# A gather-and-scatter graph layer: groups of three and three gathered tiles in place of four and three

### What is the reference?

```python
h = jnp.maximum(_layernorm(x, axis=-1), 0.0)             # x: 12500 x 48
x_i, x_j = h[dst], h[src]                                # 400000 edges, sorted by dst
tmp = jnp.concatenate([x_i, x_j, edge_attr], axis=1)     # edge_attr: 400000 x 32
hid = jax.nn.relu(tmp @ W1 + b1)                         # 128 hidden
msg = hid @ W2 + b2                                      # 48
out = x + jax.ops.segment_sum(msg, dst, num_segments=12500)
```

### What does the change do?

Every gathered group has three tiles; before, groups of four and of three took turns. A cycle thus has 24 gathered tiles and 4 picked ones, and there are 109 cycles in place of 95. The gathered groups after the last cycle's eight are 2 in place of 4, and the edges are padded with 5 empty tiles in place of 3. The picked groups go from 94 to 108, the indirect gathers of this part from 2688 to 2634, the gathered groups from 768 to 878. The rest of the diff writes the same layout for any list of group sizes; the buffer of destinations is cut to the size that each slot uses.

```diff
-STEP_TILES = (4, 3)
-TWO_STEPS = sum(STEP_TILES)
-LEAD_TILES = LEAD // 2 * TWO_STEPS
-GATHER_TILES = PERIOD // 2 * TWO_STEPS
+STEP_TILES = (3, 3)
+ROUND = len(STEP_TILES)
+ROUND_TILES = sum(STEP_TILES)
+LEAD_TILES = LEAD // ROUND * ROUND_TILES
+GATHER_TILES = PERIOD // ROUND * ROUND_TILES
 CYCLE_TILES = GATHER_TILES + TILES
-CYCLES = 95
-EXTRA = 4
-EXTRA_TILES = EXTRA // 2 * TWO_STEPS
-PAD_TILES = 3
+CYCLES = 109
+EXTRA = 2
+EXTRA_TILES = EXTRA // ROUND * ROUND_TILES
+PAD_TILES = 5
...
-        dst_bc = nodes[e_row:e_row + WIN, win_at:win_at + SLOTS * e_cols].rearrange("p (s c) -> p s c", s=SLOTS)
+        slot_cols = [STEP_TILES[u % ROUND] * P for u in range(SLOTS)]
+        slot_at = [win_at + sum(slot_cols[0:u]) for u in range(SLOTS)]
+        dst_bc = [nodes[e_row:e_row + WIN, slot_at[u]:slot_at[u] + slot_cols[u]] for u in range(SLOTS)]
...
         def step_tiles(k):
-            return STEP_TILES[k % 2]
+            return STEP_TILES[k % ROUND]
```

More of the change, by code:

```diff
@@ L159, in gnn @@
         win_at = 2 * half_stage
-        dst_bc = nodes[e_row:e_row + WIN, win_at:win_at + SLOTS * e_cols].rearrange("p (s c) -> p s c", s=SLOTS)
-        first_node = nodes[e_row:e_row + WIN, win_at + SLOTS * e_cols:win_at + SLOTS * e_cols + groups]
-        bc_at = win_at + SLOTS * e_cols + groups
+        slot_cols = [STEP_TILES[u % ROUND] * P for u in range(SLOTS)]
+        slot_at = [win_at + sum(slot_cols[0:u]) for u in range(SLOTS)]
+        dst_bc = [nodes[e_row:e_row + WIN, slot_at[u]:slot_at[u] + slot_cols[u]] for u in range(SLOTS)]
+        first_at = win_at + sum(slot_cols)
+        first_node = nodes[e_row:e_row + WIN, first_at:first_at + groups]
+        bc_at = first_at + groups
         base_bc = nodes[:, bc_at:bc_at + groups]
@@ L286, in step_tiles @@
         def step_tiles(k):
-            return STEP_TILES[k % 2]
+            return STEP_TILES[k % ROUND]
         def within(k):
-            return k // 2 * TWO_STEPS + k % 2 * STEP_TILES[0]
+            return k // ROUND * ROUND_TILES + sum(STEP_TILES[0:k % ROUND])
         def tile_of(k, it):
@@ L300, in p_tile @@
             return early_tiles + LEAD_TILES + GATHER_TILES + (c + it) * CYCLE_TILES
-        kinds = 8
+        kinds = 2 + 3 * ROUND
         def by_kind(rows):
@@ L306, in by_kind @@
             c = b + (cycles - 1) * CYCLE_TILES
-            first, n = STEP_TILES[0], CYCLE_TILES
             early = rows[:, 0:a].rearrange("p (g t) -> p g t", t=TILES)
[L309 to L314, removed]
+            lead = rows[:, a:b].rearrange("p (j t) -> p j t", t=ROUND_TILES)
+            whole = rows[:, b:c].rearrange("p (c t) -> p c t", t=CYCLE_TILES)
+            steps = whole[:, :, 0:GATHER_TILES].rearrange("p c (j t) -> p c j t", t=ROUND_TILES)
+            last = rows[:, c:c + GATHER_TILES + EXTRA_TILES].rearrange("p (j t) -> p j t", t=ROUND_TILES)
+            ends = [(sum(STEP_TILES[0:h]), sum(STEP_TILES[0:h + 1])) for h in range(ROUND)]
+            return ([early, whole[:, :, GATHER_TILES:]] + [lead[:, :, t0:t1] for t0, t1 in ends]
+                    + [steps[:, :, :, t0:t1] for t0, t1 in ends] + [last[:, :, t0:t1] for t0, t1 in ends])
         def bases_by_kind(row):
@@ L318, in bases_by_kind @@
             c = b + (cycles - 1) * (PERIOD + 1)
-            lead = row[:, a:b].rearrange("p (j h) -> p j h", h=2)
+            lead = row[:, a:b].rearrange("p (j h) -> p j h", h=ROUND)
             whole = row[:, b:c].rearrange("p (c g) -> p c g", g=PERIOD + 1)
[L321 to L324, removed]
+            steps = whole[:, :, 0:PERIOD].rearrange("p c (j h) -> p c j h", h=ROUND)
+            last = row[:, c:groups].rearrange("p (j h) -> p j h", h=ROUND)
+            return ([row[:, 0:a], whole[:, :, PERIOD]] + [lead[:, :, h] for h in range(ROUND)]
+                    + [steps[:, :, :, h] for h in range(ROUND)] + [last[:, :, h] for h in range(ROUND)])
         def fills(k, it):
@@ L369, in load_edges @@
                 cols = step_tiles(k) * P
-                sp.dma_start(dst_bc[:, u, 0:cols], dst_flat[:, ds(tile_of(k, it) * P, cols)].partition_broadcast(WIN)
+                sp.dma_start(dst_bc[u], dst_flat[:, ds(tile_of(k, it) * P, cols)].partition_broadcast(WIN)
                              ).then_inc(dst_loaded[u], 16)
@@ L991, in make_hot_t @@
                 cols = step_tiles(k) * P
-                nc.vector.tensor_scalar(lhs[0:WIN, u, 0:cols], dst_bc[:, u, 0:cols], first_node[:, ds(g, 1)], None,
+                nc.vector.tensor_scalar(lhs[0:WIN, u, 0:cols], dst_bc[u], first_node[:, ds(g, 1)], None,
                                         ALU.is_equal, ALU.add, accum_out=deg[:, u:u + 1]).then_inc(hott_ready, 1)
```

### What did one profiled run look like?

The page is one execution under the profiler, slowest core; times in us unless marked ns, Lnnn a source line. Parts: engine busy times, 40 slices in busy tenths (PEclk is TensorE's granted clock), DMA queues, the critical chain, the costliest instruction groups (busy, mean ns, idle before and its releaser), DMA issues.

```text
span 4774.3 us, 95161 instructions
## 1 busy us (share of the span) xinstructions
PE 3927.4 (82%) x21992; PEld 3397.9 (71%) x21992; DVE 2554.6 (54%) x5906; ACT 2043.4 (43%) x7414; POOL 2613.2 (55%) x2766
## 2 busy tenths in 40 slices
PE   3788888888888888888888888888888888888887
PEld 3677777777777777777777777777777777777776
DVE  3655555565555555555555555555555555555553
ACT  2444444444444444444444444444444444444443
POOL 5455555555555555555555555555555555555555
PEclk9988888888888888888888888888888888888886
DMA  4522222222222222222222222222222222222223
GB/s 146 142 80 72 75 78 79 78 78 75 76 77 76 78 74 75 76 78 76 76 75 74 77 77 77 76 76 73 77 74 77 75 77 73 78 75 79 74 79 81
DMA packets 286658, 380.47 MB, mean 80 GB/s; under 512 B 90916, under 2 KB 190549, under 8 KB 285542
## 3 DMA queue, kind: packets, MB, share of 16 engines
q0 software_dynamic: 88064, 177.91, 14.7%
q1 hardware_dynamic: 198342, 201.58, 14.6%
q10 hardware_dynamic: 208, 0.49, 0.1%
HBM read 362.58 MB, written 17.04 MB: 80 GB/s over the span
## 4 chain that ended last, share of the span: by engine, by line
another core or an unknown queue 30%; issue 19%; DVE 18%; PE 14%; DVEq 11%; SPq 4%; ACT 4%; DMA 1%; ACTq 0%
PE ps L1310 6%; DVEq L1004 5%; DVE lhs L992 5%; PE ps L1286 3%; PE ps L1294 3%; DVE gath L1001 2%; DVE work L1047 2%; DVE onehot L979 2%; DVE p_hot L1025 2%; ACT work L674 2%; DVE nodes L1014 2%; SPq L411 1%; SPq L412 1%; DVEq L1093 1%
## 5 line engine op out<-in xcount | busy, mean ns | idle before, releaser
L535 POOL DMA_INDIRECT gath<-b_table,idx x2688 | 2549.3, 948 | 2127.3 <-ACT idx L639 1294.6
L1310 PE MATMUL ps<-h_tab,p_hot 128*128 128x480 f32 (+1 forms) x6768 | 1944.0, 431 | 259.5 <-issue 255.7
L1310 PEld LDWEIGHTS ps<-h_tab,p_hot 128*128 128x128 f32 x6768 | 1449.9, 226 | 467.6 <-issue 344.3
L674 ACT ACTIVATE work<-ps,work 128x80 f32<-128x80 f32 x4136 | 1039.1, 408 | 1675.3 <-remote 1458.2
L1286 PE MATMUL ps<-rhs,lhs 96*128 96x128 f32 x5376 | 906.6, 316 | 270.1 <-DVE gath L1001 124.3
L1286 PEld LDWEIGHTS ps<-rhs,lhs 96*128 96x128 f32 x5376 | 785.3, 219 | 403.1 <-issue 331.8
L1014 DVE TENSOR_TENSOR nodes<-ps,nodes 48x48 f32 x768 | 153.7, 200 | 1611.5 <-remote 1490.1
L1294 PE MATMUL ps<-onehot,gath 128*128 128x48 f32 x5376 | 799.6, 295 | 88.4 <-ACT gath L655 75.0
L1294 PEld LDWEIGHTS ps<-onehot,gath 128*128 128x128 f32 x5376 | 783.1, 221 | 109.1 <-ACT gath L655 95.0
L1025 DVE TENSOR_TENSOR p_hot<-work,ps 128x1152 fp32r<-128x1152 f32 x376 | 506.6, 1347 | 57.7 <-PE ps L1310 34.0
L992 DVE TENSOR_SCALAR_CACHE_REDUCE lhs<-nodes 48x512 f32<-48x512 f32 (+1 forms) x768 | 520.0, 677 | 32.0 <-issue 5.7
(11 more groups left out here) (128 smaller groups left out, 1640.8 us busy)
## 6 DMA issues: line engine op xcount, KB each, us to landing
nodes<-dst_row SPq DMA_DIRECT2D x494, 96.0 KB
gath<-b_table,idx POOLq DMA_INDIRECT x2688
nodes<-dst_row SPq DMA_DIRECT2D x384, 72.0 KB
lhs<-in_edge_t SPq DMA_DIRECT2D x384, 64.0 KB
work<-key_row SPq DMA_DIRECT2D x94, 256.0 KB
lhs<-in_edge_t SPq DMA_DIRECT2D x384, 48.0 KB
rhs<-a_table SPq DMA_DIRECT2D x768, 24.0 KB
work<-in_edge_t SPq DMA_DIRECT2D x220, 32.0 KB
```

The lines of the kernel that those rows point to most:

```text
L535: pool.indirect_dma_start(gath[:, u, t, :], None, b_table, bass.IndirectOffsetOnAxis(ap=idx[:, u, t:t + 1], axis=0)).then_inc(gathered[u], 16)
L674: m = nc.scalar.activation(p_sel[:, t % 2, :, at_j], ps_run[:, q, j * words:(j + 1) * words], ACT.Copy, scale=p_mask[:, at_j, t:t + 1])
L1310: mm = nc.tensor.matmul(ps_run[:, q, 0:m * words].rearrange("p (j w) -> p j w", j=m), p_hot[:, t % 2, i, :], h_tab[:, first:first + BLOCKS ...
```

### How fast was the old version?

| what | value |
|---|---|
| time, median of 3 | 3472.74 us (3472.23 to 3473.97) |
| span of the profiled execution | 4774.3 us |
| TensorE busy | 3927.4 us, 82% |
| GpSimd busy | 2613.2 us, 55% |
| VectorE busy | 2554.6 us, 54% |
| ScalarE busy | 2043.4 us, 43% |
| granted TensorE clock in most slices | 0.8 of full speed |

### Faster or slower?

The edit cost 0.72% of the run time.

The changed kernel takes 3498.57 us (median of 4 runs, 3496.37 to 3499.56) against 3472.8 us of the kernel before measured with it: a ratio of 1.0072, 95% interval 1.006 to 1.0084. The kernel is slower by 0.7%, about 26 us. The forecast was 3660 us, between 3540 and 3770 us; the direction held, the size did not.

A forecast was written before the change was run, and what follows sets the result against it. The prediction took TensorE to bound the changed kernel: 109 cycles near 32 us, between 30.5 and 33.1 us, plus 167 us outside them gave 3660 us, between 3540 and 3770 us, with a chance of 0.90 for slower.

The forecast's parts named there:

- the 1.7 us that four tiles fewer take from TensorE's cycle: TensorE, changed kernel: four gathered tiles fewer at 0.43 us each shorten its cycle by 1.7 us.
- a shade over the cycle: GpSimd, kernel before: 28 gathers at 0.95 us plus 0.30 us gap make 35.0 us, against a 34.8 us cycle.
- 1.23 us: GpSimd's cost per gather, from 3306 us over 2688 gathers in the kernel before.
- a cycle near 32 us: Changed kernel: the expected length of one repeated cycle, set by TensorE.
- a floor of 30.5 us: TensorE's cycle after the change if not full before: 16.4 + 24 x 0.43 + about 3.7 us at full clock.
- a full TensorE at 33.1 us: TensorE's cycle after the change if it was already full before; 109 cycles plus 167 us give 3775 us.
- put at 167 us: Time outside the cycles: 154 us before the first gather and 13 us after the last.
- 34.6 us of work a cycle: TensorE, kernel before: busy 40.7 us of a 48.5 us profiled cycle at clock 0.85, taken to full clock.
- the engines' order leaves less slack and the floor is not reached: Changed kernel: VectorE, at about 25 of 31 us a cycle, was to keep TensorE above 30.5 us.
- its sum of 3490 us: Whole time of the changed kernel if TensorE's cycle were 30.5 us.
- The rival named: GpSimd alone paced the kernel and TensorE follows in its idle time, ending at 3406 us; chance of faster 0.06.
- the 66 us that fewer gathers would have saved: GpSimd alone, changed kernel: 54 gathers fewer at 1.23 us each save 66 us.

### Why was the prediction right in direction and wrong in size?

The main cause: before, GpSimd paced the kernel by its indirect gathers; after, TensorE does by its matmuls, and the time that the one engine set and the time that the other sets lie within 1%. An undisturbed trace of the kernel before has 2688 gathers starting every 1.251 us with about 3 us of other waits in all: 95 us before the first, 3362 us of gathers and 11 us behind the last = 3468 us, while TensorE idles 6.6% of the steady part. After the change TensorE is busy for 999.82 us of 1000 in its matmul rows; the wait that is left ahead of z, seen in its weight loads, is 25 us of 3000. GpSimd's 24 gathers of a cycle, 24 x 1.25 = 30.0 us, now wait for a cycle of 30.79 us (32.72 us in the first fifteen, which also carry the groups of the first 64 tiles, and mostly 30.48 us after them). The trade by the spans: TensorE's busy time grows from 3227.4 to 3432.2 us, +204.8 us, and its idle time shrinks from 240.7 to 64.4 us, -176.3 us; the sum is the +28.5 us between the two spans. By the cycle it is 109 x 30.79 against 95 x 34.99 us, 3356 against 3324 us.

Four kernels show it. Taking one matmul of nine from each picked run left the kernel before at 3469.4 against 3469.0 us, and brought the changed kernel down from 1.0072 to 0.9903 of the kernel before, where GpSimd's 30.0 us a cycle held it from the sixteenth cycle on. Leaving out 382 gathers brought the kernel before down to 3228.9 us, to the point where TensorE was full at 32.45 us a cycle; leaving out 437 gathers of the changed kernel brought 14 us of their 546, 5 of which lie between the two measurements of the kernel before.

Point by point:

- The direction, and TensorE as the limit after the change, were right. So was the 1.7 us that four tiles fewer take from TensorE's cycle: 32.45 - 30.79 = 1.66 us. Gathers at 0.95 us and a gap of 0.30 us, 35.0 us for the 28 of a cycle, were right: the undisturbed cycle is 34.99 us. The prediction wrote this down as "a shade over the cycle" and put 1.23 us in its place, because it took the first gather to start at 154 us as in the trace that it had. It starts at 95 us, and with 1.25 us the sum closes to within a few us. A sum that explains the whole time by one engine alone was at hand and was given the rank of one of two.
- The step that failed: "a cycle near 32 us" for the changed kernel, set between a floor of 30.5 us and a full TensorE at 33.1 us. The cycle measured 30.79 us. Over 109 cycles the 1.21 us are 132 us of the 161 us by which the forecast missed; 24 us more are the time outside the cycles, put at 167 us and measured at about 143, and 5 us are rounding.
- Behind the 33.1 us stood the belief that TensorE might already be full, from busy time times mean clock: 0.84 of 48.5 us at 0.85, 34.6 us of work a cycle. The work of the old cycle is 32.45 us on average and 32.03 us in the steady part, where the share was read. Three things can be read in the disturbed trace. The 48.5 us are a mean over all cycles, while the stretch from which the share was read has 47.8 us (20 cycles from 2036.75 to 2992.75 us), which makes 34.1 us. TensorE's clock was lower while it worked than while it stood still: in steps of 1 us it averages 0.84 under the matmuls and 0.92 in the gaps, so the mean clock of all time counts too much, and the product falls to 33.7 us. The last 1.7 us down to 32.03 us are not accounted for. In part they may be how waiting matmuls are drawn: one that stands alone takes 0.34 us (at 2428.88 us), nine in a row 1.90 us, 0.21 us each.
- The floor put together from single steps at full clock was good, and it was set aside with "the engines' order leaves less slack and the floor is not reached". Its 30.5 us are the steady cycle of 30.48 us; VectorE was busy for 806 us of 1000, and what TensorE still waited for it ahead of z came to at most 25 us of 3000. That its sum of 3490 us lies only 9 us under the measured 3498.57 us is in part luck: it left out that the first fifteen cycles take 2.24 us more each, 34 us, and had the time outside the cycles 24 us too long. With that time as measured the same floor would have given 3467 us, under the kernel before, so its place on the slower side was luck too.
- The rival named, GpSimd alone pacing both kernels and an end at 3406 us, had the kernel before right and the changed one wrong. TensorE could follow in its idle time only down to 30.79 us a cycle, so of the 66 us that fewer gathers would have saved nothing was seen.

By the Trainium skill, Perfetto Trace Analysis, section Identifying the Most-Contended Engine, matmul busy time is a poor measure of how near TensorE is to its limit, because pipelined matmuls look smaller in the trace, and the busy share of weight loads is to be used beside the share of peak arithmetic. In the disturbed trace matmul busy time misled as well, but the other way: times clock it overstated the work. In the undisturbed traces the matmul rows told the limit plainly (1000 of 1000 us where TensorE paced the kernel, 934 where it didn't), and weight loads stood at only 903 us of 1000 in the kernel that TensorE paced. Still, the 25 us that TensorE waited ahead of z show only in its weight loads.

### What carries over to other kernels?

Compare a profile's own span with the timed runs first: where they were apart here, durations of VectorE, ScalarE, GpSimd and of TensorE at the full clock agreed with the undisturbed trace, but busy shares, waits and the start of the first gather did not. Sum each engine's own steps and see which one closes on the measured time. When work was moved here from the engine that set the pace to a nearly full one, the new time was the larger of the two engines' sums, taken stretch by stretch, and not something between a floor and a ceiling. Here 28 gathered tiles give 35.0 us for GpSimd against 32.45 us for TensorE, and 24 give 30.0 against 30.79 (in the steady part 32.03 and 30.48): the balance lies between them, so shifting this whole step overshoots it. No kernel between the two was measured.

### What did the runs show of the hardware beyond this?

An indirect gather of 128 rows of 512 bytes holds GpSimd for 0.945 us, and the next starts 0.30 us after its end even when nothing is waited for: 1.251 us each, through 3362 us. One such gather lands about 6 us after its issue (minimum, median and maximum 5.8, 6.1 and 6.5 us in the trace after), with others in flight; in the changed kernel VectorE waited for landings 7.9 us in all. By the Trainium skill, DMA: Bandwidth & Descriptors, section Anatomy of one DMA — SWDGE (gpsimd) path, a transfer costs about 2.0 us plus its bytes over 436 GB/s, which makes an estimate of 2.15 us for 64 KB. The landing measured here is nearly three times that.

The same kernel gave one profiled execution with a span of 4774.3 us at a mean clock of 0.850 and one of 3468.1 us at 0.99. In the first VectorE and ScalarE stood still for up to 7 us at a time between 1000 and 4000 us, behind releasers that the trace doesn't show, and TensorE for up to 5 us. What held them is not known. Behind such a stop the clock fell to its lower level. These two rows of that trace ran at a granted clock of 0.50, which is 1.2 GHz, where the same steps took 0.83 and 2.21 us at the full 2.4 GHz:

```profile
2409.81 1.62 PE L1286 MATMUL ps<-rhs,lhs 96*128 96x128 f32 x6 [4.88 <-issue]
...
2412.36 3.95 PE L1310 MATMUL ps<-h_tab,p_hot 128*128 128x480 f32 x9
```
